# Small feed-forward: VectorE and ScalarE normalise the first two groups, TensorE transposes spread the scales, and the last steps update first

**Trace summary.** The page is one execution under the profiler, slowest core; times in us unless marked ns, Lnnn a source line. Parts: engine busy times, 40 slices in busy tenths (PEclk is TensorE's granted clock), DMA queues, the critical chain, the costliest instruction groups (busy, mean ns, idle before and its releaser), DMA issues. The chain is left out here.

```text
span 1513.7 us, 45040 instructions
## 1 busy us (share of the span) xinstructions
PE 1365.6 (90%) x18450; PEld 907.7 (60%) x18450; DVE 1172.6 (77%) x2465; ACT 825.7 (55%) x1334; POOL 577.9 (38%) x661
## 2 busy tenths in 40 slices
PE   4999999999999959996999999976994687899998
PEld 1777777777777723333777777763661344566665
DVE  5788888998888858985688888966897775566564
ACT  2567766765555427763675775526873473333331
POOL 2255666642232067703653654520457113221100
PEclk9999999999999979998899999957997797999999
DMA  6102211100101000000000000000000002233533
GB/s 257 22 19 62 61 21 19 22 19 18 21 17 20 13 1 1 1 1 8 15 16 16 16 17 16 16 1 1 3 3 1 1 1 50 66 72 95 119 72 99
DMA packets 25531, 49.27 MB, mean 33 GB/s; under 512 B 7408, under 2 KB 8432, under 8 KB 24688
## 3 DMA queue, kind: packets, MB, share of 16 engines
q1 hardware_dynamic: 25328, 46.40, 12.7%
HBM read 29.59 MB, written 4.72 MB: 23 GB/s over the span
## 5 line engine op out<-in xcount | busy, mean ns | idle before, releaser
L510 DVE TENSOR_REDUCE sb_ring<-banks 128x16 f32<-128x1024 f32 x192 | 234.2, 1220 | 54.9 <-PE banks L256 33.7
L414 ACT ACTIVATE sb_ring<-banks 128x1024 f32<-128x1024 f32 x192 | 196.5, 1024 | 142.1 <-PE banks L280 138.9
L513 DVE TENSOR_TENSOR sb_ring<-banks,sb_ring 128x1024 f32<-128x1024 f32 x192 | 235.1, 1225 | 6.6
L304 PE MATMUL banks<-sb_ring 128*64 128x18 f32 x6144 | 217.0, 214 | 2.6 <-DVE sb_ring L525 2.6
L304 PEld LDWEIGHTS banks<-sb_ring 128*64 128x64 f32 x6144 | 198.7, 140 | 33.1 <-issue 33.0
L280 PE MATMUL banks<-sb_pack_first,sb_ring 128*128 128x128 f32 x1536 | 210.9, 281 | 1.8 <-DVE sb_ring L513 1.8
L280 PEld LDWEIGHTS banks<-sb_pack_first,sb_ring 128*128 128x128 f32 x1536 | 172.8, 143 | 53.5 <-issue 49.2
L672 POOL TENSOR_SCALAR sb_ring<-sb_x,sb_mean,sb_rstd 128x128 f32<-128x128 f32 x120 | 94.9, 794 | 211.3 <-PE banks L216 211.3
L256 PE MATMUL banks<-sb_G,sb_ring 32*64 32x256 f32 x3072 | 133.4, 403 | 6.6 <-DVE sb_ring L513 3.5
L756 POOL TENSOR_SCALAR sb_G<-sb_G 128x512 bf16<-128x512 f32 (+1 forms) x48 | 92.1, 1918 | 72.4 <-ACT sb_G L485 70.6
L1647 ACT ACTIVATE sb_ring<-banks 128x512 f32<-128x512 f32 x80 | 47.8, 597 | 127.6 <-PE banks L1596 127.6
(11 more groups left out here) (277 smaller groups left out, 2705.8 us busy)
## 6 DMA issues: line engine op xcount, KB each, us to landing
sb_G<-scratch_comb SPq DMA_DIRECT2D x64, 256.0 KB, 5.7
sb_G<-sb_ring SPq DMA_DIRECT2D x736, 16.0 KB
sb_x<-in_x SPq DMA_DIRECT2D x8, 512.0 KB, 7.0
out_x<-sb_x SPq DMA_DIRECT2D x8, 512.0 KB
sb_G<-in_ctxT SPq DMA_DIRECT2D x4, 768.0 KB, 5.4
sb_G<-in_pack_early SPq DMA_DIRECT2D x1, 2688.0 KB, 16.1
sb_pack_rest<-in_pack_rest SPq DMA_DIRECT2D x1, 2399.5 KB, 21.3
scratch_comb<-sb_ring SPq DMA_DIRECT2D x8, 64.0 KB, 1.5
```

Source lines behind the costliest of these rows:

```text
L304: mm = pe.matmul(OB[h, 2 * VW * c:2 * VW * c + 2 * VW], lhsT=pt[:, t % 2, P * c + 64 * b:P * c + 64 * b + 64], rhs=vb[:, g % 2, j, b, c, : ...
L414: act.activation(pt[:, t % 2, :].rearrange("p (g n) -> p g n", g=2), sb["banks"][:, 4:6, :], ACT.Exp).then_inc(s_exp, 1)
L510: dve.tensor_reduce(out=nmx[:, t % 2, :].rearrange("p (g h) -> p g h", g=4), in_=scores, axis=AX.X, op=ALU.max).then_inc(s_max, 1)
L513: dve.tensor_tensor(heads(sx[:, t % 2, :]), scores, nmx[:, t % 2, :].rearrange("p (g h) -> p g h", g=4) .unsqueeze(3).to_broadcast([P, 4, ...
```

**Timings so far.**

| | value |
|---|---|
| median of 3 runs | 1507.2 us (1505.12 to 1515.55) |
| profiled execution | 1515.51 us, its span 1513.7 us |
| PE busy over the span | 1365.6 us (90%) |
| DVE busy over the span | 1172.6 us (77%) |
| ACT busy over the span | 825.7 us (55%) |
| POOL busy over the span | 577.9 us (38%) |
| from the first normalisation to the last instruction of the stage | 543.93 to 688.10 us |
| DVE busy in the stretch 620 to 630 us | 9.72 of 10 us |
| granted TensorE clock, 550 to 560 us | 0.50 |
| granted TensorE clock, 570 to 680 us | 1.00 |

**Reference program.**

```python
def _L0_ffn_ref(x, Win, bin_, W1, b1, W2, b2, Wout, bout):   # M = 64, INNER = 16
    s = jnp.einsum('btd,dm->btm', x, Win) + bin_
    h = jax.nn.relu(s[..., None] * W1 + b1)
    g = jnp.einsum('btmh,mh->btm', h, W2) + b2
    out = jnp.einsum('btm,md->btd', g, Wout) + bout
    return out

def bitnet_linear(x, W, b):
    w_scale = jnp.maximum(jnp.mean(jnp.abs(W)), 1e-05)
    qW = jnp.sign(W) * (jnp.abs(W) > 0.5 * w_scale).astype(W.dtype)
    i_scale = jnp.maximum(jnp.max(jnp.abs(x)), 1e-08) / 127.0
    qx = jnp.clip(jnp.round(x / i_scale), -128.0, 127.0)
    out = jnp.einsum('...i,oi->...o', qx, qW) * (w_scale * i_scale)
    return out + b
```

**Modification.** The first group is normalised by VectorE and the second by ScalarE, at the start of the stage; GpSimd does the groups from the third on, each ahead of the bias of the group two before it. The two reductions of GpSimd across the partitions are replaced: TensorE transposes the column into a row in bank DB, VectorE reduces the row and spreads the result along a row, and TensorE transposes that back into a column in DB. The weight sums move to steps 5 to 11, the context maxima start one step earlier, the weight scales are made in step 13, and the ternary weights in steps 14 to 17, two to a step. The context scale is made in step 20 instead of 23. From step 21 on VectorE does the update ahead of the copy of the gathered group.

```diff
@@ -795,10 +795,12 @@
 def shrink_ffn(nc, sb, ps, sem):
 
     s_sel = sem("f_selector")
+    s_first, s_second = sem("f_first_normed"), sem("f_second_normed")
     s_norm, s_turn, s_ht, s_sh, s_sT = sem("f_normed"), sem("f_turned"), sem("f_ht_ready"), sem("f_shrunk"), sem("f_sT_ready")
     s_split, s_ex, s_hid = sem("f_split"), sem("f_expanded"), sem("f_hid_ready")
-    s_zero, s_sum, s_all, s_scale, s_thr, s_lt = (sem(n) for n in ("q_zeroed", "q_summed", "q_all", "q_scaled", "q_thr", "q_lt"))
-    s_cmax, s_call, s_cscale = sem("ctx_max"), sem("ctx_allmax"), sem("ctx_scale")
+    s_zero, s_sum, s_scale, s_thr, s_lt = (sem(n) for n in ("q_zeroed", "q_summed", "q_scaled", "q_thr", "q_lt"))
+    s_cmax, s_cscale = sem("ctx_max"), sem("ctx_scale")
+    s_row, s_one, s_spread, s_col = (sem(n) for n in ("q_row", "q_row_done", "q_spread", "q_column"))
     s_gm, s_gT, s_dn, s_base, s_x = sem("f_gathered"), sem("f_gT_ready"), sem("f_down"), sem("f_base"), sem("f_x")
     x, xn = sb["x"], sb["xn4"]
     hi, mid, low, rest = sb["f_hi"], sb["f_mid"], sb["f_low"], sb["f_rest"]
@@ -808,7 +810,7 @@
     x4 = x[:].rearrange("p (g j) f -> p g (j f)", j=4)
     hid = sb["G3"][:].rearrange("p (r c n) -> p r c n", r=2, c=NC)
     EB, DB, GB, TB, SB = ps[0:4], ps[4], ps[5], ps[6], ps[7]
-    LAST = 9
+    LAST, W_AT, C_AT = 9, 12, 19
 
     def steps(program):
         for s in range(NG + LAST):
@@ -821,7 +823,12 @@
         @block.tensor
         def _(pe):
             def turn(g):
-                pe.wait_ge(s_norm, g + 1)
+                if g == 0:
+                    pe.wait_ge(s_first, 1)
+                elif g == 1:
+                    pe.wait_ge(s_second, 1)
+                else:
+                    pe.wait_ge(s_norm, g - 1)
                 after(pe, s_ht, g)
                 for j in range(4):
                     mm = pe.transpose(TB[:, P * j:P * j + P], xn[:, g % 2, j, :], sb["ident"][:])
@@ -863,6 +870,26 @@
                                    start=True, stop=True)
                 mm.then_inc(s_dn, 1)
 
+            def across(s):
+                for n, (first, width, src) in enumerate(((W_AT, len(WS), sb["wsum"]), (C_AT, 1, sb["amax"]))):
+                    if s == first:
+                        pe.wait_ge(s_sum, len(WS))
+                        if n:
+                            pe.wait_ge(s_cmax, NG + 1)
+                        after(pe, s_x, s - 7)
+                        pe.transpose(DB[0:width, 0:P], src[:], sb["ident"][:]).then_inc(s_row, 1)
+                    if s == first + 1:
+                        after(pe, s_x, s - 7)
+                        pe.wait_ge(s_spread, n + 1)
+                        pe.transpose(DB[:, 0:width], sb["q_row"][0:width, :], sb["ident"][0:width, 0:width]).then_inc(s_col, 1)
+
+            def across_read(s):
+                for n, first in enumerate((W_AT, C_AT)):
+                    if s == first:
+                        pe.wait_ge(s_one, n + 1)
+                    if s == first + 1:
+                        pe.wait_ge(s_cscale if n else s_scale, 1)
+
             def program(s):
                 turned, shrunk, wide, mixed, out = (at(s, n) for n in (1, 2, 4, 5, 7))
                 for half in range(2):
@@ -873,8 +900,11 @@
                         turn(turned)
                     if half == 1 and shrunk is not None:
                         shrink(shrunk)
+                    if half == 1:
+                        across(s)
                     if mixed is not None:
                         gather(mixed, half)
+                across_read(s)
                 if out is not None:
                     down(out)
 
@@ -882,6 +912,13 @@
 
         @block.scalar
         def _(act):
+            def normalise_second():
+                for j in range(4):
+                    t = 4 + j
+                    ins = act.activation(xn[:, 1, j, :], x[:, t, :], ACT.Identity, bias=sb["nmr"][:, t:t + 1],
+                                         scale=sb["rstd"][:, t:t + 1])
+                ins.then_inc(s_second, 1)
+
             def relus(g):
                 after(act, s_gm, g - 1)
                 for c in range(NC):
@@ -894,10 +931,17 @@
                 if g is not None:
                     relus(g)
 
+            normalise_second()
             steps(program)
 
         @block.vector
         def _(dve):
+            def normalise_first():
+                for j in range(4):
+                    ins = dve.tensor_scalar(xn[:, 0, j, :], x[:, j, :], sb["mean"][:, j:j + 1], sb["rstd"][:, j:j + 1],
+                                            ALU.subtract, ALU.mult)
+                ins.then_inc(s_first, 1)
+
             def copy_ht(g):
                 dve.wait_ge(s_turn, g + 1)
                 after(dve, s_sh, g - 1)
@@ -939,11 +983,18 @@
                 dve.tensor_reduce(out=sb["wsum"][0:k, WS[n]:WS[n] + 1], in_=sb["b_" + n][0:k, :], axis=AX.X, op=ALU.add,
                                   apply_absolute_value=True).then_inc(s_sum, 1)
 
+            def over_row(n, width, op):
+                dve.wait_ge(s_row, n + 1)
+                dve.tensor_reduce(out=sb["q_one"][0:width, n:n + 1], in_=DB[0:width, 0:P], axis=AX.X, op=op).then_inc(s_one, 1)
+                dve.wait_ge(s_one, n + 1)
+                dve.tensor_copy(sb["q_row"][0:width, :], sb["q_one"][0:width, n:n + 1].to_broadcast([width, P])
+                                ).then_inc(s_spread, 1)
+
             def weight_scales():
-                dve.wait_ge(s_all, 1)
+                dve.wait_ge(s_col, 1)
                 for n in names:
                     w = slice(WS[n], WS[n] + 1)
-                    ins = dve.tensor_scalar(sb["wscale"][:, w], sb["wall"][:, w], 1.0 / WCOUNT[n], 1e-5, ALU.mult, ALU.max)
+                    ins = dve.tensor_scalar(sb["wscale"][:, w], DB[:, w], 1.0 / WCOUNT[n], 1e-5, ALU.mult, ALU.max)
                 ins.then_inc(s_scale, 1)
                 dve.wait_ge(s_scale, 1)
                 dve.tensor_scalar(sb["wthr"][:], sb["wscale"][:], 0.5, None, ALU.mult)
@@ -953,6 +1004,7 @@
                 k = CTX if n == "d2v" else P
                 w, width = slice(WS[n], WS[n] + 1), sb["b_" + n].shape[1]
                 dve.wait_ge(s_thr, 1)
+                after(dve, s_lt, 2 * i)
                 dve.tensor_scalar(sb["wtmp"][0:k, 0:width], sb["b_" + n][0:k, :], sb["wnthr"][0:k, w], None,
                                   ALU.is_lt).then_inc(s_lt, 1)
                 dve.wait_ge(s_lt, 2 * i + 1)
@@ -965,41 +1017,48 @@
                                   op=ALU.max, apply_absolute_value=True).then_inc(s_cmax, 1)
 
             def ctx_scale():
-                dve.wait_ge(s_call, 1)
-                dve.tensor_scalar(sb["isc"][:], sb["amaxall"][:], 1e-8, 1.0 / 127.0, ALU.max, ALU.mult).then_inc(s_cscale, 1)
+                dve.wait_ge(s_col, 2)
+                dve.tensor_scalar(sb["isc"][:], DB[:, 0:1], 1e-8, 1.0 / 127.0, ALU.max, ALU.mult).then_inc(s_cscale, 1)
                 dve.wait_ge(s_cscale, 1)
                 dve.reciprocal(sb["inv"][:], sb["isc"][:])
                 dve.tensor_scalar(sb["osc"][:], sb["wscale"][:], sb["isc"][:, 0:1], None, ALU.mult)
                 dve.memset(sb["stat"][:], 0.0)
 
             def beside(s):
-                if s == 0:
+                if s == 1:
                     dve.memset(sb["wsum"][:], 0.0)
                     dve.memset(sb["roundc"][:], ROUND)
                     dve.memset(sb["stat"][:], 0.0).then_inc(s_zero, 1)
                     dve.wait_ge(s_zero, 1)
-                if 1 <= s <= len(names):
-                    weight_sum(names[s - 1])
-                if 3 <= s < 3 + NG:
-                    ctx_max(s - 3)
-                if s == 10:
+                if 5 <= s < 5 + len(names):
+                    weight_sum(names[s - 5])
+                if 2 <= s < 2 + NG:
+                    ctx_max(s - 2)
+                if s == W_AT:
+                    over_row(0, len(WS), ALU.add)
+                if s == W_AT + 1:
                     weight_scales()
-                if 11 <= s < 11 + len(names):
-                    ternary(s - 11, names[s - 11])
-                if s == 4 + NG:
+                if W_AT + 2 <= s < W_AT + 6:
+                    for i in range(2 * (s - W_AT - 2), min(2 * (s - W_AT - 1), len(names))):
+                        ternary(i, names[i])
+                if s == C_AT - 1:
                     dve.wait_ge(s_cmax, NG)
                     dve.tensor_reduce(out=sb["amax"][:], in_=sb["stat"][:], axis=AX.X, op=ALU.max).then_inc(s_cmax, 1)
-                if s == 7 + NG:
+                if s == C_AT:
+                    over_row(1, 1, ALU.max)
+                if s == C_AT + 1:
                     ctx_scale()
 
             def program(s):
-                for lag, do in ((6, copy_gT), (8, update), (3, copy_sT), (3, split), (1, copy_ht)):
+                ends = ((8, update), (6, copy_gT)) if s >= NG + 5 else ((6, copy_gT), (8, update))
```

(25 more changed lines are left out.)

**After the run.** Run time went down by 0.65%.

The changed kernel took 1503.33 us (median of 10 runs, 1499.62 to 1505.43) against 1512.19 us for the kernel before in the same comparison (10 runs, 1505.12 to 1517.01). The ratio is 0.9935, with a 95% interval of 0.9916 to 0.9954: faster by 0.65%, 8.9 us by the medians. That is inside the forecast range and about twice the forecast gain of 4.6 us.

What follows compares the result with a forecast made beforehand. The prediction took TensorE to set the pace in the feed-forward's steady part and GpSimd to be on the path in its fill. It summed 5.1 + 1 - 1.5 = 4.6 us less, so 1502.6 us, range 1497 to 1509.

Steps and rivals of the forecast that it cites:

- the fill: Start of the small feed-forward, path through GpSimd's first normalisations: second transposes near 547.0 instead of 552.10, 5.1 us less.
- the drain: End of the small feed-forward: 0.75 us of copy gone from ahead of an update, context scale gone; 1 us less.
- new cost: TensorE waiting for VectorE at four places before overwriting the bank, and ternary weights two to a step: 1.5 us more.
- the steady part: Middle of the small feed-forward: TensorE sets the pace, 7.66 us a group; nothing taken from GpSimd is on the path.
- the context scale: Gone from the very end of the small feed-forward's drain, about 0.5 us by estimate, counted within the drain's 1 us.
- The route to a slower kernel: VectorE late in steps 12 to 17, stopping TensorE 1 to 2 us each; halved-clock fill: 1509 us; slower by over 1%: 0.03.

**Why the prediction came out at half of the gain.**

The forecast was 4.6 us less, 1502.6 us, as the sum of 5.1 us in the fill, 1 us in the drain and 1.5 us of new cost. The median was 1503.3 us, but against a kernel before of 1512.2 us in the same comparison: the gain was 0.65%, about twice the forecast. That the median lies within 1 us of the forecast time is luck: the forecast started from 1507.2 us, a median of three executions, 5 us below the later one, and its sum missed half of the gain.

The main cause of the measured outcome is that the change takes the last reduction across the partitions away from GpSimd, and it acts in the stage behind the one that was changed. With this reduction alone put back in the changed kernel the time was 1514.8 us, 1.0003 of before, and the whole gain was gone.

- **The sum ended where the feed-forward ends, and so left out the largest term.** The prediction said of the steady part that nothing taken from GpSimd is on the path there, which held but for a wait of TensorE of 0.29 us behind the first reduction, and it gave the last reduction no term at all but 0.5 us for the context scale. Behind that reduction GpSimd's next tensor operation started 6.7 us late, in the causal attention, where ScalarE waited 2.03 us for it and TensorE 1.51 us, and TensorE's granted clock then fell to 0.50 for 10 us. From the first to the third batch that stage took 15.30 us before and 9.02 us after. With one small GpSimd operation placed behind the reduction that had been put back, which takes the pause in the drain, the time was 1507.5 us, 0.9946 of before, so the pause and where it falls are the cause and not the reduction by itself. The trace of before shows the pause behind both reductions; what followed the last one was not asked.
- **What the pause is worth in time came out differently in three kernels, and why stays open.** Taking the pause out of the causal attention by the same small operation was worth 0.0057 of the time in the changed kernel, 0.0015 in the kernel before with the first two groups moved to VectorE and ScalarE, and 0.0006 in the kernel before as it was. The last has an interval (0.9979 to 1.0009) that leaves out the 0.0042 that 6.3 us would be, though all three traces show the 9.02 us. Neither of the last two is clear of the noise.
- **The fill was right in its mechanism and a little small:** 5.1 us were forecast and 6.3 us measured. The second transposes came 5.0 us earlier, as forecast. The rest of the path to the first expand was taken as unchanged, but it became 1.26 us shorter; 0.85 us of that is one cast of VectorE, 1.41 us beside GpSimd's bias add and 0.56 us without it. Done alone, this part took the feed-forward from 148.1 to 141.2 us and the kernel to 0.9937 of before, which is as much as the whole change; in the whole change 4.0 of the 6.3 us were given back inside the feed-forward.
- **The new cost was put too low:** 1.5 us were forecast for the shared bank and the doubled ternary steps, and the stretch from the first expand to the last relus grew by 4.0 us. The bank's two waits in the steady part are 0.40 and 0.62 us, and the relus slip by 1.4 us there. With one ternary weight a step the last relus started 3.0 us earlier after the first, so most of it was the pairing, which falls on a VectorE that was busy 9.7 of 10 us. The small compare took 1.11 us with GpSimd at work and 0.27 us without. The Trainium skill, in "GPSIMD Engine Reference", section 8, says that GpSimd shares its SBUF interfaces with VectorE and contends with some of its instructions; these two rows agree with that.
- **The drain was put too high:** 1 us was forecast and 0.1 us measured. The copy put behind the update delayed the update after it by some 0.2 us, and the last down projection, with the granted clock falling from 1.00 to 0.50, took 1.73 us where it had taken 1.13 us.
- The route to a slower kernel, by late splits and a fill at the halved clock, was half there: VectorE did fall behind, for 4.0 us, but the fill paid for it.

So inside the feed-forward the traces have 2.2 us less where 4.6 were forecast, and the 6.3 us in the stage behind it were not in the sum at all. Together these are 8.5 us, near the 8.9 us between the medians. The rest of the differences between the two traces lies in unchanged code in one execution each: 2.7 us more ahead of the feed-forward, 1.0 us less ahead of the first batch and 3 us less at the end of the causal attention, and 2.1 us less in the stages behind it. No run here ties them to the change.

**What to carry to other kernels.**

When a change takes the last special operation of an engine out of a stage, look at the first operation of that engine in the next stage: idle time put down to "issue", with a reconfiguration row in it, is a cost that belongs to the operation before. If the operation has to stay, an ordinary operation of no use placed behind it, where the engine is idle, takes the pause there: in the changed kernel this gave back what the removal gives (0.9946 against 0.9935), while in the kernel before it changed the trace in the same way and the time by no more than its noise (0.9994), so measure it. And work that one engine does beside the path should be spread thin: two small jobs in one step of a full VectorE cost more in the trace (3.0 us over seven jobs) than in steps of their own, though that is too little for the times here to show.

**What the runs showed of the hardware.**

- After a reduction across the partitions GpSimd's next tensor operation came 6.7 to 7.1 us late in every trace that had one, while a memset in between started without a pause: it ran at 699.22 us, and the bias behind it only at 707.77 us.
- A stop of TensorE of 1.51 us, at whose end its granted clock fell to 0.50 for 10 us, went with a loss of 6.28 us; behind it the clock was at 1.00 for some 250 us. In the three traces with the pause in the causal attention (the kernel before, the same with the first two groups moved, and the changed kernel with the last reduction put back) the first to third batch took 15.30, 14.20 and 15.59 us, and in the five without it 9.02 us each time, to the hundredth.
- A 128x128 compare of VectorE took 1.11 us beside a bias add of GpSimd and 0.27 us without it, and a 128x512 cast 1.41 and 0.56 us.
